# Context keys rounded on ScalarE, with GpSimd left to make their remainder

## The diff under test

`split` keeps the rounding of the context keys for the first batch alone. For the other 15, ScalarE writes the rounded keys with a new function `k_round`, put at fixed places of its list, and GpSimd waits for it and makes the remainder. The wait for the earlier scores (`s_mm`), which guards the buffer of the rounded keys, moves to ScalarE with the write. The loads stay as they are.

```diff
             def split(g, u):
                 eng.wait_ge(k_in[u], 16 * g + 16)
-                if g > 0:
-                    eng.wait_ge(s_mm[u], g)
-                eng.tensor_scalar(kT[HI][:, u, :, 0:KC], kraw[:, :, :], 1.0, 0.0, ALU.mult, ALU.add).then_inc(k_hi, 1)
+                if g + u == 0:
+                    eng.tensor_scalar(kT[HI][:, 0, :, 0:KC], kraw[:, :, :], 1.0, 0.0, ALU.mult, ALU.add).then_inc(k_hi, 1)
                 eng.wait_ge(k_hi, 2 * g + u + 1)
...
+            def k_round(g, u):
+                act.wait_ge(k_in[u], 16 * g + 16)
+                if g > 0:
+                    act.wait_ge(s_mm[u], g)
+                nc.scalar.copy(kT[HI][:, u, :, 0:KC], kraw[:, :, :]).then_inc(k_hi, 1)
...
# even(s): g = 2 * s
                 exp(g, 1)
+                k_round(g + 1, 0)
                 o(g, 0)
                 pt(g, 1)
...
                 v(g + 1, 0)
                 o(g, 1)
+                k_round(g + 1, 1)
                 if ks:
                     sign_w(ks[-1])
...
# odd(s): g = 2 * s + 1
                 exp(g, 1)
+                if s < SUPER - 1:
+                    k_round(g + 1, 0)
...
# between the stages
+            qk(0, 4)
+            k_round(0, 1)
+            qk(0, 5)
...
             for j in range(2, 8):
                 qk(1, j)
+                if j == 2:
+                    k_round(2, 1)
...
             for j in range(2, 5):
                 qk(2, j)
+                if j == 2:
+                    k_round(4, 1)
...
             qk(3, 2)
             sign_w(4)
+            k_round(6, 1)
```

More of the change, by code:

```diff
@@ L696, in _ @@
             first_q(1, 1)
-            for j in range(4, 6):
-                qk(0, j)
+            qk(0, 4)
+            k_round(0, 1)
+            qk(0, 5)
             std_of(2)
```

## The program it belongs to

```python
# x: (16, 112, 512); ctx: (16, 375, 512); wq, wk, wv, wo: (512, 512); hidden width of the FFN 1408
h = layernorm(x)
q, k_new, v_new = h @ wq.T, h @ wk.T, h @ wv.T
k = concatenate([ctx, k_new], axis=1)          # the context serves as keys and as values, unprojected
v = concatenate([ctx, v_new], axis=1)
o = softmax(q @ k.T / sqrt(512)) @ v @ wo.T
x = x + tanh(g_xattn) * o
x = x + tanh(g_ffn) * ffn(layernorm(x))         # gated FFN: 8-bit activations, ternary weights
```

## The kernel as it stood

| what | value |
|---|---|
| median of 3 runs | 391.11 us (390.14 to 391.87) |
| the profiled execution's own time | 390.8 us |
| its span | 388.8 us |
| PE busy | 378.6 us (97%) |
| DVE busy | 232.3 us (60%) |
| POOL busy | 210.7 us (54%) |
| ACT (ScalarE) busy | 206.5 us (53%) |
| chain that ended last: PE, POOL, DVE, DMA | 67%, 12%, 8%, 6% |

### One profiled run, no edit

One profiled execution on the slowest core, in us unless ns is written; L12 is line 12 of the kernel. 1 busy time (PEld: TensorE's weight loads), 2 busy tenths in 40 slices (PEclk: granted clock), 3 DMA queues, 4 the chain that ended last, 5 costly groups with the idle time before them and its releaser, 6 DMA issues.

```text
span 388.8 us, 5776 instructions
## 1 busy us (share of the span) xinstructions
PE 378.6 (97%) x1916; PEld 278.3 (72%) x1927; DVE 232.3 (60%) x480; ACT 206.5 (53%) x318; POOL 210.7 (54%) x155
## 2 busy tenths in 40 slices
PE   6999999999999999999999999999999999999996
PEld 5898867898878897778887778888664444444454
DVE  5796475344645322543112433678899788989875
ACT  3544454325453367575556454465754765564653
POOL 4448999881699953699845790002232244244121
PEclk9999999999999999999999999999999999999999
DMA  6956796874677851674865486657323344645532
GB/s 208 350 222 208 281 280 214 280 255 151 181 237 264 286 193 42 227 239 125 292 209 212 145 278 214 215 210 259 54 35 76 83 80 105 108 99 109 117 100 81
DMA packets 44412, 71.20 MB, mean 183 GB/s; under 512 B 27364, under 2 KB 27620, under 8 KB 44132
## 3 DMA queue, kind: packets, MB, share of 16 engines
q1 hardware_dynamic: 44132, 70.43, 58.8%
q10 hardware_dynamic: 256, 0.46, 0.3%
HBM read 57.38 MB, written 7.34 MB: 166 GB/s over the span
## 4 chain that ended last, share of the span: by engine, by line
PE 67%; POOL 12%; DVE 8%; DMA 6%; ACT 3%; issue 3%; SPq 0%; DVEq 0%; ACTq 0%; POOLq 0%
PE bank L1225 57%; POOL v_lo L467 5%; PE bank L1465 4%; POOL kT_lo L453 3%; POOL v_hi L465 2%; DVE hid L1095 2%; DMA ffn_raw<-wffn 2%; DMA vraw<-ctx 2%; PE bank L1333 2%; POOL kT_hi L451 1%; DMA wraw<-wqT 1%; DVE wk_lo L897 1%; PE bank L1315 1%; PE bank L1235 1%; ACT hid L754 1%
## 5 line engine op out<-in xcount | busy, mean ns | idle before, releaser
L1225 PE MATMUL bank<-ffn_ternary,xqT 128*128 128x512 bf16 (+1 forms) x330 | 68.6, 361 | 1.1 <-DVE hid L1095 0.8
L1225 PEld LDWEIGHTS bank<-ffn_ternary,xqT 128*128 128x128 bf16 x336 | 32.2, 98 | 37.2 <-issue 4.6
L467 POOL TENSOR_TENSOR v_lo<-vraw,v_hi 125x1536 fp32r<-125x1536 f32 x16 | 56.1, 3507 | 1.3
L496 POOL TENSOR_SCALAR hq<-hid 128x768 bf16<-128x768 f32 (+1 forms) x26 | 19.9, 777 | 59.9 <-ACT hid L760 59.9
L453 POOL TENSOR_TENSOR kT_lo<-kraw,kT_hi 128x1500 fp32r<-128x1500 f32 x16 | 50.2, 3137 | 1.3
L754 ACT ACTIVATE hid<-bank,xdq 128x512 f32<-128x512 f32 (+1 forms) x42 | 25.9, 642 | 31.7 <-PE bank L1225 31.5
L451 POOL TENSOR_SCALAR kT_hi<-kraw 128x1500 fp32r<-128x1500 f32 x16 | 23.1, 1445 | 33.5 <-PE bank L1225 30.1
L465 POOL TENSOR_SCALAR v_hi<-vraw 125x1536 fp32r<-125x1536 f32 x16 | 23.7, 1482 | 18.3 <-PE bank L1225 8.2
L485 POOL TENSOR_SCALAR xc<-xc,xmul 128x512 f32<-128x512 f32 x14 | 9.7, 692 | 42.7 <-DVE xmul L1089 42.7
L1465 PE MATMUL bank<-ffn_ternary,hqT 128*128 128x512 bf16 x138 | 32.2, 379 | 0.3
L1095 DVE SCALAR_TENSOR_TENSOR hid<-bank,xdq,hid 128x512 f32<-128x512 f32 (+1 forms) x42 | 28.6, 699 | 5.1 <-ACT hid L754 5.0
(11 more groups left out here) (162 smaller groups left out, 934.3 us busy)
## 6 DMA issues: line engine op xcount, KB each, us to landing
ffn_raw<-wffn SPq DMA_DIRECT2D x24, 704.0 KB, 5.3
vraw<-ctx SPq DMA_DIRECT2D x16, 768.0 KB, 4.7
kraw<-ctxT SPq DMA_DIRECT2D x16, 750.0 KB, 5.5
ot<-o_dram SPq DMA_DIRECT2D x14, 256.0 KB, 3.1
x<-x SPq DMA_DIRECT2D x7, 512.0 KB, 4.6
out<-yb SPq DMA_DIRECT2D x13, 256.0 KB, 2.2
xb<-x SPq DMA_DIRECT2D x14, 224.0 KB, 4.9
o_dram<-ob SPq DMA_DIRECT2D x14, 224.0 KB, 4.9
```

Source lines behind the costliest of these rows:

```text
L467: eng.tensor_tensor(vv[LO][0:CK, u, 0:3, :], vraw[0:CK, :, :], fr(vv[HI][0:CK, u, 0:3, :]), ALU.subtract).then_inc(v_split[u], 1)
L496: eng.tensor_scalar(hq[:, u, a], hid[:, u, a], -MAGIC, 1.0, ALU.add, ALU.mult).then_inc(hq_ok[u], 1)
L1225: ins = nc.tensor.matmul(dst, a, b, start=(n == 0), stop=(n == len(pairs) - 1))
```

## Measured

Change in run time: +6.0%.

The changed kernel takes 414.76 us (median of 4 runs, 413.41 to 415.29) against 390.84 us before on the same chip (also 4 runs): ratio 1.0605, 95% interval 1.0569 to 1.064, so by the ratio about 23.7 us slower. The forecast was 402.5 us with a range up to 407.5 us.

A forecast was written before the change was run, and what follows sets the result against it. The prediction took TensorE, busy 97% of the span, to bound the attention. Four odd groups' stalls cost 8 to 14 us, less 0.6 us from relieving GpSimd, on 390.84 us before: 402.5 us predicted, range 396 to 407.5 us.

The forecast's parts named there:

- the direction and the first cause: Whole kernel slower by over 0.5%, chance 0.92; odd groups' first rounding, at 103.4 instead of 95.7 us, delays the last remainder.
- the size of one wait: TensorE's stall per odd group for the late last keys' remainder: about 3.5 us, or about 2.2 us with the fastest landing.
- TensorE has nothing else to do, so four groups cost 8 to 14 us: Four odd groups: each stall of TensorE, about 3.5 or 2.2 us, adds fully to the time, less 0.6 us won.
- the exp that waits behind the rounding in ScalarE's list is late by less and hides under this: Odd groups: the exp's delay is smaller than the last remainder's, 120.4 instead of 116.6 us, and adds nothing.
- elsewhere, between the stages, the rounding has room: Outside the odd groups' late roundings, ScalarE's roundings between the attention stages fit in; no cost was counted for them.

## Looking back

### Why the prediction was right and wrong

**Right: the direction and the first cause.** The forecast was that relief of GpSimd could win back 0.6 us at most, and that the odd groups would pay: ScalarE comes to the first rounding only behind the even group's second exp, the one raw buffer is freed late, the second batch's load holds ScalarE, and the last remainder is late. That is the main cause of the loss: with the odd groups' roundings put back on GpSimd, the loss fell from 6.05% (1.0605, interval 1.0569 to 1.064) to 1.7% (1.0172, interval 1.0117 to 1.0226), about 17 of 23.7 us. With all 15 roundings left on ScalarE but those of the odd groups placed some instructions earlier, it fell just as far (1.0195, interval 1.0125 to 1.0264). So for this part it was the place in ScalarE's list, not ScalarE's time (15 roundings of 1.45 us).

**Roughly right: the size of one wait.** 3.5 us per odd group were forecast (its own times for the last remainder of group 3, 120.4 less 116.6 us, give 3.8 us); TensorE waited 2.54, 2.82, 2.80 and 3.11 us, together 11.3 us, inside the 8 to 14 us of the forecast. The rounding took 1.45 us where 1.65 us was assumed.

**Wrong: "TensorE has nothing else to do, so four groups cost 8 to 14 us".** This step counted a wait at its length and put what comes behind it at nothing. In three of the four odd groups the granted clock fell to 1.2 GHz during or behind the waits, and the 12 matmuls of the next scores took 4.14, 5.02 and 4.30 us; in the fourth, at the full clock, they took 2.75 us. That is 5.2 us on top of the 11.3 us of waits, and the two make most of the 16.9 us that the four stages lost. When the waits were partly filled with small matmuls, the clock stayed at 2.4 GHz and group 3's scores took 2.75 us instead of 5.02 us, though they began about as long behind the product ahead of the waits (3.79 and 3.98 us). That filling took the whole kernel from 6.05% to 4.2% over the time before (1.0423, interval 1.035 to 1.0497), some 7 us by the ratios, while the two traces differ by 3.0 us. The page "TensorE: Matmul & The Clock Gate" of the Trainium skill, section "What's actually happening", says that a gate sets the array's clock by how busy TensorE has recently been; the trace agrees, with a granted clock of 0.50 in group 3's second scores behind the waits and of 1.00 when these were filled.

**Right, though the waits look otherwise: "the exp that waits behind the rounding in ScalarE's list is late by less and hides under this".** Of the 11.3 us, 6.1 us are waits for the exp, 2.08 of the 2.82 us in group 3 and all 2.80 us in group 5. But the second scores need the last remainder, and in all four odd groups they began 0.05 us behind its end (63.31 and 63.36 us, 125.45 and 125.50, 187.33 and 187.38, 250.38 and 250.43). With an earlier exp they could not have begun sooner.

**Wrong: "elsewhere, between the stages, the rounding has room".** This step put at nothing what cost about 6.3 us in the trace, and 1.7% stayed with the odd groups' roundings put back on GpSimd. Together with the 5.2 us of slow matmuls this is most of the 12.3 us by which the measured 414.76 us passed the forecast of 402.5 us. The largest part of the 1.7% is the order of the loads. All go through one queue in order, and the load of an FFN weight stands behind one of keys, which waits for the raw buffer. A late remainder holds both: ScalarE waited 4.90 us for a weight ahead of copies that TensorE needed. Moving one rounding, that of group 6's second batch, ahead of the weight in ScalarE's list cut this wait to 0.30 us and the kernel from 1.7% to 0.8% (1.0082, interval 1.0053 to 1.0111). Of the rest, a delay of VectorE by GpSimd is shown below; the last of it was not separated, and the start of the first stage slipped by 1.00 us in one trace and by 0.07 us in that with the odd groups' roundings put back.

### What to carry to other kernels

Work moved to an engine that executes in order comes when its list reaches it, not when its inputs are ready: compare that moment with the moment at which the old engine did it, and follow what the later end frees, above all a single buffer and every transfer queued behind its load. A wait of a nearly full TensorE is not to be counted at its length alone, since the matmuls behind it can run at half the clock. When a list is rearranged, look for the next thing in the queue that moves with it: one rounding later by one product freed VectorE for 2 us and made it wait 6.5 us elsewhere.

### What the hardware showed that was not expected

The length of a wait of TensorE did not decide whether the clock fell. In the changed kernel it fell to 0.50 in an odd group within the transposes behind a wait of 2.08 us, and stayed at 1.00 behind one of 2.80 us in another. With the first rounding of each odd group moved ahead of the even group's second exp, it fell to 0.50 behind a single wait of 2.02 us ahead of group 6's first scores; in the changed kernel a wait of 1.95 us at the same place left it at 1.00. What decides between them stays open.

A product of VectorE on 112x2 elements took 2.33 us with the odd groups' roundings put back on GpSimd: it began at 80.71 us and ended at 83.04 us, when GpSimd's remainder on two inputs, 79.91 to 83.03 us, ended too. With that remainder made later, so that the two no longer met, the product took 0.16 us. The page "SBUF — State Buffer" of the Trainium skill, section "Who interferes with whom", says that a VectorE instruction with two SBUF inputs contends with a GpSimd instruction that reads SBUF, and that the port pair they share is an exclusive lock; the two ends, 0.01 us apart, agree.

GpSimd and ScalarE took the same time for the rounding of 128x1500 float32: 1.44 and 1.45 us.
